# Two-layer attention block on one core: tail weights summed and scaled in slots 0 to 3, split in slots 29 to 31, O reloaded in half chunks

**Trace summary.** One profiled execution on the slowest core, in us unless ns is written; L12 is line 12 of the kernel. 1 busy time (PEld: TensorE's weight loads), 2 busy tenths in 40 slices (PEclk: granted clock), 3 DMA queues, 4 the chain that ended last, 5 costly groups with the idle time before them and its releaser, 6 DMA issues.

```text
span 568.5 us, 17917 instructions
## 1 busy us (share of the span) xinstructions
PE 524.8 (92%) x6864; PEld 369.4 (65%) x6864; DVE 444.5 (78%) x1383; ACT 467.8 (82%) x923; POOL 455.8 (80%) x446
## 2 busy tenths in 40 slices
PE   4888999999999999999999999997988998788886
PEld 3555766667666676666766676665788785546564
DVE  5877888888888888888888888877786575689822
ACT  3688989999899998999989998989873868483983
POOL 5687888888888888888888888896965956664995
PEclk9989999999999999999999999999989999999999
DMA  8522434244332432324333243358018000000001
GB/s 211 128 66 62 93 87 116 57 109 94 87 106 58 118 90 84 105 58 122 84 90 100 63 118 85 95 151 315 38 39 296 2 3 2 1 1 3 1 20 57
DMA packets 36436, 48.55 MB, mean 85 GB/s; under 512 B 10728, under 2 KB 17792, under 8 KB 36352
## 3 DMA queue, kind: packets, MB, share of 16 engines
q1 hardware_dynamic: 34240, 46.88, 30.0%
q10 hardware_dynamic: 2112, 0.54, 0.4%
HBM read 12.79 MB, written 9.44 MB: 39 GB/s over the span
## 4 chain that ended last, share of the span: by engine, by line
PE 72%; ACT 7%; POOL 7%; DVE 7%; issue 6%; DMA 1%; POOLq 0%; DVEq 0%; ACTq 0%
PE psum L561 11%; PE psum L617 10%; PE psum L618 10%; PE psum L515 6%; PE psum L599 6%; PE psum L597 6%; PE psum L517 6%; PE psum L598 6%; PE psum L516 6%; PE psum L620 2%; ACT xn L1140 2%; POOL h_lo L2096 2%; POOL rstd L1968 1%; POOL p_hlb L2103 1%; PE psum L772 1%
## 5 line engine op out<-in xcount | busy, mean ns | idle before, releaser
L2023 POOL TENSOR_TENSOR p_hl<-p,p_hl 128x512 f16<-128x512 f32 x288 | 327.6, 1161 | 51.8 <-ACT p_hl L1216 47.9
L1495 DVE CUSTOM_DVE_ANT_0 max_junk<-psum,mask_s 128x1024 bf16<-128x1024 f32 (+7 forms) x256 | 190.4, 753 | 33.7 <-issue 33.6
L1215 ACT ACTIVATE p<-psum 128x512 f32<-128x512 f32 x288 | 176.7, 614 | 15.0 <-PE psum L620 14.2
L1216 ACT ACTIVATE p_hl<-psum 128x512 f16<-128x512 f32 x288 | 178.0, 618 | 0.0
L597 PE MATMUL psum<-v_all,p_hl 128*128 128x65 f16 x1152 | 125.5, 193 | 1.7 <-POOL p_hl L2023 1.7
L617 PE MATMUL psum<-q_hl,k_hh 128*128 128x512 f16 (+3 forms) x384 | 125.6, 327 | 1.4 <-ACT p_hl L1216 1.4
L598 PE MATMUL psum<-v_all,p_hl 128*128 128x64 f16 x1152 | 125.6, 193 | 0.0
L599 PE MATMUL psum<-v_all,p_hl 128*128 128x65 f16 x1152 | 125.2, 194 | 0.0
L618 PE MATMUL psum<-q_hm,k_l 128*128 128x512 f16 (+3 forms) x384 | 122.2, 327 | 0.0
L597 PEld LDWEIGHTS psum<-v_all,p_hl 128*128 128x128 f16 x1152 | 107.6, 98 | 16.5 <-POOL p_hl L2023 1.8
L598 PEld LDWEIGHTS psum<-v_all,p_hl 128*128 128x128 f16 x1152 | 106.7, 97 | 4.9
(11 more groups left out here) (205 smaller groups left out, 1103.6 us busy)
## 6 DMA issues: line engine op xcount, KB each, us to landing
k_hh<-st_hi SPq DMA_DIRECT2D x64, 128.0 KB, 2.3
o_scratch<-o_sb SPq DMA_DIRECT2D x16, 512.0 KB, 2.6
o_in<-o_scratch SPq DMA_DIRECT2D x4, 2048.0 KB, 9.9
q_hl<-st_hi SPq DMA_DIRECT2D x32, 128.0 KB, 2.3
q_hl<-st_lo SPq DMA_DIRECT2D x32, 128.0 KB, 2.3
k_l<-st_lo SPq DMA_DIRECT2D x32, 128.0 KB, 2.3
q_hm<-st_hi SPq DMA_DIRECT2D x32, 128.0 KB, 2.3
x_sb<-in_L_attn_a_x SPq DMA_DIRECT2D x4, 256.0 KB, 4.0
```

The source lines that it names most:

```text
L1215: nc.scalar.activation(p32[:, ring_at(u, r), :], src, ACT.Exp, scale=SCALE_A).then_inc(exp_done, 1)
L1216: nc.scalar.activation(p_hl[:, u % 2, 0, BANK * r:BANK * (r + 1)], src, ACT.Exp, scale=SCALE_A).then_inc(phi_done, 1)
L1495: nc.vector.tensor_tensor_reduce(out=max_junk[:, n % 2, 0:cols], in0=max_banks(v, j, 0, cols), in1=mask_s[:, S - cols:S], scale=1.0, scala ...
L2023: nc.gpsimd.tensor_tensor(p_hl[:, u % 2, 1, cols], p32[:, ring_at(u, r), :], p_hl[:, u % 2, 0, cols], ALU.subtract)\
```

**Starting point.**

| what | us |
|---|---|
| median of three runs | 571.45 (571.4 to 573.11) |
| the profiled execution | 570.38, span 568.5 |
| TensorE busy | 524.8 (92%) |
| ScalarE busy | 467.8 (82%) |
| GpSimd busy | 455.8 (80%) |
| VectorE busy | 444.5 (78%) |

**Reference program.**

```python
x = x + attn_a(layernorm(x), Wq, Wk, Wv, bq, bk, bv, Wo, bo)   # 16 heads of 64, causal softmax, then out @ Wo + bo
x = x + ffn(layernorm(x), w1, b1, w2, b2)                      # relu(x @ w1 + b1) @ w2 + b2, width 512
x = x + attn_b(layernorm(x), W_qk, W_v, alibi_slope)           # one head of 128, ALiBi bias, causal softmax
x = x + ffn(layernorm(x), w1, b1, w2, b2)
# x is (2, 1024, 128) float32
```

**Change tried.** The sums of squares of the tail's weights (ScalarE) move from slot 30 to the start and slot 0, the matmul that adds them up over the partitions and the transposition of Wv2 from ahead of slot 31 to slot 0, and the scales from slot 31 to slots 0 to 3; the tiny operations behind the scales go from VectorE to GpSimd. The high halves of the tail's weights are made in slots 29 and 30 between exponentials and not among the block copies of the tail, Wo's in two halves, the low halves all at once ahead of slot 31. The diagonal of the output bias is made by ScalarE, not VectorE, and its matmul goes into slot 29. Wo is loaded once instead of twice, w1 and w2 at the start; they lie where the second input buffer of O goes, so that buffer's first load waits for the low halves and comes in slot 31, not 29. Each chunk of O is read in two half chunks with a semaphore each.

The bodies of moved helpers that stay as they are stand once, where they are added.

```diff
--- before.py
+++ after.py
...
+    PREP_AT = HEADS - 3
+    HIGH_AT = {(HEADS - 3, 1): 0, (HEADS - 3, 2): 1, (HEADS - 2, 0): 2, (HEADS - 2, 1): 3, (HEADS - 2, 2): 4}
...
-    bo_diag = wv2_t
...
+    raws = places[0]
...
-    places[0] = before_o
-    wo_first = sb("wo_first", [P, OB, E], F32)
-    assert places[0] <= before_o + 2 * QT * P * SIZE[F32]
-    places[0] = weights
+    places[0] = raws
...
-    assert places[0] <= staged
...
-    assert places[0] <= before_p
+    bo_diag = sb("bo_diag", [P, E], F32)
+    assert places[0] <= wv_at + OB * CT * P * SIZE[F32]
...
-        o_back = [sem("o_back0"), sem("o_back1")]
+        o_back = [[sem(f"o_back{c}_{half}") for half in range(2)] for c in range(2)]
...
-            sp.dma_start(wo_first[:, :, :], Wo.rearrange("(k p) e -> p k e", p=P)).then_inc(wo_in, 16)
+            sp.dma_start(wo_raw[:, :, :], Wo.rearrange("(k p) e -> p k e", p=P)).then_inc(wo_in, 16)
...
+            sp.dma_start(w1_raw[:, :], w1).then_inc(late_in, 16)
+            sp.dma_start(w2_raw[:, :, :], w2.rearrange("(m p) e -> p m e", p=P)).then_inc(late_in, 16)
...
-            def load_outputs(c):
+            def load_outputs(c, half):
...
-                sp.dma_start(o_in[c % 2][:, :, :, :], o_dram[PP * b:PP * (b + 1), :, t0:t0 + CT, :].rearrange("h p t n -> p h t n"))\
-                    .then_inc(o_back[c % 2], 16)
+                blocks = slice(PP // 2 * half, PP // 2 * (half + 1))
+                pairs = slice(PP * b + PP // 2 * half, PP * b + PP // 2 * (half + 1))
+                sp.dma_start(o_in[c % 2][:, blocks, :, :], o_dram[pairs, :, t0:t0 + CT, :].rearrange("h p t n -> p h t n"))\
+                    .then_inc(o_back[c % 2][half], 16)
...
             for u in range(HEADS):
...
-                    load_outputs(0)
-                if u == HEADS - 3:
-                    sp.wait_ge(piece_lo, 4 * PAIRS)
+                    load_outputs(0, 0)
+                    load_outputs(0, 1)
+                if u == HEADS - 1:
...
-                    for n in range(2):
-                        sp.wait_ge(k_moved[n], moved_by(HEADS - 2 + n))
-                        sp.wait_ge(q_moved[n], moved_by(HEADS - 2 + n))
-                    sp.dma_start(wo_raw[:, :, :], Wo.rearrange("(k p) e -> p k e", p=P)).then_inc(late_in, 16)
-                    sp.dma_start(w1_raw[:, :], w1).then_inc(late_in, 16)
-                    sp.dma_start(w2_raw[:, :, :], w2.rearrange("(m p) e -> p m e", p=P)).then_inc(late_in, 16)
-                    load_outputs(1)
+                    sp.wait_ge(wts_lo_done, 6)
+                    load_outputs(1, 0)
+                    load_outputs(1, 1)
...
-                sp.wait_ge(ot_full, OB * (c - 1))
-                load_outputs(c)
+                for half in range(2):
+                    sp.wait_ge(ot_full, OB * (c - 2) + OB // 2 * (half + 1))
+                    load_outputs(c, half)
...
             def turn_maxima(v):
...
+                if v == PREP_AT + 2:
+                    pe.wait_ge(row_made, 2)
...
-                            pe.wait_ge(bo_done, 1)
+                            pe.wait_ge(row_made, 1)
...
+                def bias_row_made():
+                    pe.wait_ge(piece_lo, pieces_after(u))
+                    pe.wait_ge(v_lo_done, units_after(u))
+                    pe.wait_ge(tail_made, 1)
+                    nc.tensor.matmul(bank(MISC)[:, 2 * P:3 * P], ones[:, :], bo_diag[:, :], start=True, stop=True).then_inc(prep_full, 1)
                 def rows():
+                    if u == PREP_AT:
+                        bias_row_made()
...
+                if u == 0:
+                    pe.wait_ge(bo_done, 1)
+                    pe.wait_ge(tail_sq, 6)
+                    nc.tensor.matmul(bank(6)[:, 3 * P:3 * P + 6], ones[:, :], tail_sums[:, :], start=True, stop=True).then_inc(prep_full, 1)
+                    nc.tensor.transpose(bank(6)[:, P:2 * P], wv2_raw[:, :], ident[:, :]).then_inc(prep_full, 1)
...
-                    last = nc.tensor.matmul(bank(6)[:, 0:1], wo_first[:, k, :], b_cols[:, 2, k:k + 1], start=(k == 0), stop=(k == OB - 1))
+                    last = nc.tensor.matmul(bank(6)[:, 0:1], wo_raw[:, k, :], b_cols[:, 2, k:k + 1], start=(k == 0), stop=(k == OB - 1))
...
             for u in range(HEADS - 1):
...
-            pe.wait_ge(mrow_done, HEADS)
-            pe.wait_ge(tail_sq, 6)
-            nc.tensor.matmul(bank(MISC)[:, 0:6], ones[:, :], tail_sums[:, :], start=True, stop=True).then_inc(prep_full, 1)
-            pe.wait_ge(small_in, 80)
-            nc.tensor.transpose(bank(MISC)[:, P:2 * P], wv2_raw[:, :], ident[:, :]).then_inc(prep_full, 1)
-            pe.wait_ge(tail_made, 1)
-            nc.tensor.matmul(bank(MISC)[:, 2 * P:3 * P], ones[:, :], bo_diag[:, :], start=True, stop=True).then_inc(prep_full, 1)
...
             def turn_block(c, blk):
...
-                if blk == 0:
-                    pe.wait_ge(o_back[c % 2], 16 * (c // 2 + 1))
+                if blk % (OB // 2) == 0:
+                    pe.wait_ge(o_back[c % 2][blk // (OB // 2)], 16 * (c // 2 + 1))
...
-                    pe.wait_ge(wts_lo_done, 1)
+                    pe.wait_ge(wts_lo_done, 2)
...
-                    pe.wait_ge(wts_lo_done, 3)
+                    pe.wait_ge(wts_lo_done, 4)
...
-                    pe.wait_ge(wts_lo_done, 4)
+                    pe.wait_ge(wts_lo_done, 5)
...
-                    pe.wait_ge(wts_lo_done, 5)
+                    pe.wait_ge(wts_lo_done, 6)
...
+            def tail_square(n):
+                if n == 0:
+                    act.wait_ge(wo_in, 16)
+                elif n == 1:
+                    act.wait_ge(small_in, 80)
+                elif n == 4:
+                    act.wait_ge(late_in, 32)
+                if n:
+                    act.wait_ge(tail_sq, n)
+                raw, col = ((wo_raw, 0), (wqk_raw, 3), (wv2_raw, 4), (b1_sb, 5), (w1_raw, 1), (w2_raw, 2))[n]
+                raw = raw[:]
+                if len(raw.shape) == 3:
+                    junk = tail_junk[:, 0:raw.shape[1], :]
+                else:
+                    junk = tail_junk[:, :, :].rearrange("p k e -> p (k e)")[:, 0:raw.shape[1]]
+                nc.scalar.activation(junk, raw, ACT.Square, accum_out=tail_sums[:, col:col + 1]).then_inc(tail_sq, 1)
...
+            tail_square(0)
...
+            for n in range(1, 4):
+                tail_square(n)
...
+            for n in range(4, 6):
+                tail_square(n)
...
+            def tail_high(n):
+                if n == 0:
+                    act.wait_ge(tail_ready, 1)
+                    act.wait_ge(row_made, 1)
+                half = OB // 2
+                hi, raw, g = ((wo_hi[:, 0:half, :], wo_raw[:, 0:half, :], 0), (wo_hi[:, half:OB, :], wo_raw[:, half:OB, :], 0),
+                              (w1_hi[:, :], w1_raw[:, :], 1), (w2_hi[:, :, :], w2_raw[:, :, :], 2),
+                              (wqk_hi[:, :], wqk_raw[:, :], 3), (wv2_hi[:, :], wv2_t[:, :], 4))[n]
+                nc.scalar.mul(hi, raw, tail_gains[:, g:g + 1]).then_inc(wts_hi_done, 1)
             def act_slot(u):
+                def tail_weights(part):
+                    if (u, part) == (HEADS - 3, 0):
+                        nc.scalar.mul(bo_diag[:, :], ident[:, :], bo_all[:, 0:1]).then_inc(tail_made, 1)
+                    if (u, part) in HIGH_AT:
+                        tail_high(HIGH_AT[u, part])
...
                 def project(half):
...
+                tail_weights(0)
...
+                tail_weights(1)
...
+                tail_weights(2)
...
-            def tail_squares():
-                act.wait_ge(small_in, 80)
-                act.wait_ge(late_in, 48)
-                for n, raw in enumerate((wo_raw, w1_raw, w2_raw, wqk_raw, wv2_raw, b1_sb)):
...
-                    nc.scalar.activation(junk, raw, ACT.Square, accum_out=tail_sums[:, n:n + 1]).then_inc(tail_sq, 1)
-            def tail_high(n):
...
-            for u in range(HEADS - 2):
+            for u in range(HEADS - 1):
...
-            exponentials(HEADS - 2, 0)
-            exponentials(HEADS - 2, 1)
-            tail_squares()
-            for r in range(2, NU):
-                exponentials(HEADS - 2, r)
+            tail_high(5)
...
             def block_high(c, blk):
...
-            tail_high(0)
...
-            tail_high(1)
-            tail_high(2)
-            tail_high(3)
...
-            tail_high(4)
...
+            def tail_norm():
+                dve.wait_ge(prep_full, 2)
+                nc.vector.tensor_scalar(tail_norms[:, :], bank(6)[:, 3 * P:3 * P + 5], float(E) * TOP_SQ, TINY_SQ, ALU.mult, ALU.add).then_inc(tail_normed, 1)
+                dve.wait_ge(tail_normed, 1)
+                nc.vector.scalar_tensor_tensor(out=tail_norms[:, 1:2], in0=bank(6)[:, 3 * P + 5:3 * P + 6], scalar=TOP_SQ, in1=tail_norms[:, 1:2],
+                                               op0=ALU.mult, op1=ALU.add).then_inc(tail_normed, 1)
```

(97 more changed lines are left out.)

**Estimate beforehand.** TensorE's last products were taken to wait on GpSimd's low halves, delayed by ScalarE's squares and the power. 571.45 - 4.6 (3.41 + 1.19) - 1 (relief) + 1 (start) = 566.85, so 567.0 us, range 563.5 to 570.5.

**Effect.** About level: a run takes 0.45% less time than it did.

The changed kernel took 568.78 us in the median (567.5 to 570.95, 16 runs) against 571.6 us (568.99 to 573.11, 16 runs): a ratio of 0.9955, 95% interval 0.9938 to 0.9972, so 2.6 us less.

A forecast was written before the change was run, and what follows sets the result against it.

The forecast's parts named there:

- The squares: Slot 30: ScalarE's squares of tail weights leave GpSimd idle 3.41 us on the path; moving them gains that.
- The power on GpSimd: Between GpSimd's low halves: the power for the tail scales, 1.19 us on the path, gained by moving it out.
- The scalings in slots 29 and 30: ScalarE scales halves of weights there, spread between exponentials; nothing charged against GpSimd, as its backlog covers it.
- The relief of VectorE and ScalarE in the tail: VectorE loses small scale operations in slot 31, ScalarE four scalings among the block copies; 1 us more gain estimated.
- The start: ScalarE's squares before value copies and slot 0's projection: pauses of 1.51 and 1.59 us absorb most of 3.8; 1 us charged.
- The late second chunk of O: Read only about 403 us, lands by 413, before its blocks near 415; half chunks help; nothing charged.

**Why the prediction was right, and which of its terms were not.**

The main cause of the measured gain is that slot 30 no longer lasts longer than its neighbours. In the kernel before, ScalarE squared the tail's weights there for 3.8 us and VectorE made the diagonal of the output bias ahead of the first maximum, 1.21 us; the slot took 13.06 us where slot 29 took 11.40. With these two alone taken out of the kernel before (the diagonal is then made by ScalarE), it took 568.16 us in the median, 2.14 us less at equal granted clock (the time that is left when what a run owes to its mean TensorE clock is taken out; plus or minus 0.26), and the whole change gives 1.97 us (plus or minus 0.22). The changed kernel gets there in two parts: in its trace slots 29 and 30 are 1.2 us shorter and slot 31, up to the end of TensorE's wait for its eighth low half, 1.0 us.

**The direction, right; the size, inside the range but too large.** The forecast was 567.0 us, with 563.5 to 570.5 as its range; 568.78 us was measured. The gain was forecast at about 4.5 us and measured at 2.6, of which 2.0 at equal clock. The forecast named ScalarE's squares, GpSimd starved behind them, and TensorE's last products behind GpSimd, and with the squares put back into slot 30 of the changed kernel, beside the scalings that stand there now, 3.2 of 3.8 us of ScalarE work came back on the time.

**The squares, 3.41 us charged: mis-sized, and one cause missed.** The forecast took GpSimd's whole pause as gain. The pause was nearly as long as ScalarE's delay, 3.8 us, but the slot was held from two sides: with only the squares taken out of the kernel before, the time at equal clock fell by 0.8 us, since the diagonal on VectorE then delayed the maxima for slot 31 and with them TensorE. The forecast never priced the diagonal's move. With both out it was 2.1 us. What the diagonal alone is worth, with the squares left in, no run shows. Nor is the price of the squares one number: 3.2 us in the changed kernel is more than squares and diagonal together gave in the kernel before. The length of a pause next to the path is not what its removal is worth.

**The power on GpSimd (the operation that makes the scales' start values), 1.19 us charged: worth nothing by itself.** It stood in the chain of waits, in the middle of a run of low halves without a pause, and looked like pure gain. Taken out in a kernel that had neither squares nor diagonal in slot 30, it moved the time by 0.1 us, within noise, because an idle time of 1.60 us opened where 0.44 us had been: the first exponentials of slot 31 come no earlier. There TensorE still ran the matmuls of the scales and the bias ahead of slot 31's scores. The step that failed is to add up terms along one chain: with the squares gone GpSimd is ahead, the wait for slot 31's exponentials ends last, and the second term is no longer on the path. What the power would cost in the changed kernel, where those matmuls are gone too, no run shows.

**The scalings in slots 29 and 30, nothing charged: nothing found; the bias row, not in the sum, cost 0.5 us.** The slots last 11.69 and 11.60 us in the changed kernel and 11.40 each in the kernel before without squares and with the diagonal on ScalarE. The traces put the difference down to the bias row, which the change moves there: its matmul takes 0.30 us of TensorE right ahead of the one that closes slot 29, and VectorE's copy of it, 0.29 us, stands ahead of slot 30's first maximum, which starts 0.2 us later behind the shift.

**The matmuls ahead of slot 31, not in the sum: the source of what slot 31 gave.** TensorE's first scores of slot 31 come 1.36 us behind the shift of the maxima and not 2.61, so they gain 1.25 us; 1.0 us is left at the wait for the eighth low half. That the 1.0 us comes from the matmuls and the wait that no longer stand ahead of the slot is read from the traces only, no run took them out alone.

**The relief of VectorE and ScalarE in the tail, 1 us estimated: not found.** The kernel before without squares and diagonal in slot 30 keeps all those operations in slot 31 and the tail and is as fast as the changed one (0.17 us less, plus or minus 0.30), though by the traces it is 0.2 us behind it at the wait for the eighth low half of slot 31. What the change takes from VectorE there it gives back beside GpSimd: the weights' low halves, six in a row ahead of slot 31, took 1.60 us for each 128x512 of w1 and w2 and 1.25 us for 128x128, and GpSimd's low halves beside them 1.32 us instead of 1.12. With the weights' low halves cut to four columns GpSimd returned to 1.12 us and 0.5 us was gained (plus or minus 0.31), although the zeros written for it cost 0.6 us in slots 4 to 8 of its trace; so my estimate of what the low halves cost in their new place is 1.1 us. By the Trainium skill, page "SBUF — State Buffer", section "Who interferes with whom", a VectorE instruction with two inputs in SBUF contends with a GpSimd instruction that reads SBUF; the trace agrees, with these durations.

**The start, 1 us charged: 0.1 to 0.2 us.** ScalarE's pauses before the value copies and before slot 0's projection took most of the squares in: of 1.51 and 1.59 us, 0.47 and 0.60 are left. The row that shifts the maxima comes at 59.82 us after and 59.70 before, and at 376.96 and 376.76.

**The late second chunk of O, nothing charged: right only with the half chunks.** The reload was issued at 409.9 us, not at about 403 as forecast, since it waits for the last of the weights' low halves. With whole chunks TensorE waited 0.8 us for that transfer and the time rose by 0.95 us at equal clock (plus or minus 0.30). The forecast had said that the half chunks help here, without a number. For chunks 2 and 3 TensorE waits in neither trace, so their halves show no gain.

So the sum came near for partly wrong reasons: 4.6 us of gain in slots 30 and 31 and 1 us behind them were charged against 1 us at the start; slots 29 to 31 gave 2.2 us in the traces, the rest nothing that was found, and the start took nearly nothing. That the result lies inside the range is owed to the range's width and, for some 0.4 us, to the clock.

**What to carry to other kernels.**

Where an engine in the chain of waits shows a pause, look at what the other engines do in the same stretch before taking its length as the gain: a second operation of a third of the length can hold the same stage, and the pause's cause taken out alone then shows only part of its length, here 0.8 of 3.4 us. Count only one term per stage along a chain, and compare the stage's length with a neighbour's that lacks the extra work: 13.06 against 11.40 us gave the 1.7 us of slot 30 at once. When small work is moved away from the end, read what it must share with where it lands, here a buffer (the late reload, 0.95 us unless halved), TensorE and VectorE around the shift of the maxima (the bias row, 0.5 us) and SBUF beside GpSimd (about 1.1 us by the estimate above). And read an experiment's own price from stages that it should leave alone: the zeros of one edit hid 0.6 of the 1.1 us that it was made to measure.

**What the runs showed of the hardware.**

A tiny VectorE operation on SBUF can take about as long as the GpSimd instruction beside it. In the kernel before without squares and with the diagonal on ScalarE, a product of two columns, 128x1, took 1.04 us beside a low half of 1.12 us that GpSimd had begun at 404.93. Not each one does: the next product, beside the same run of low halves, took 0.15 us.

```profile
405.06 1.04 DVE L1677 TENSOR_TENSOR out_scale<-tail_inv,gains_inv 128x1 f32<-128x1 f32 x1
406.03 0.15 DVE L1678 TENSOR_TENSOR out_scale<-tail_inv 128x1 f32<-128x1 f32 x1
```

With the power left out as well, GpSimd was idle at that point, and the first of the two took 0.15 us:

```profile
404.42 0.15 DVE L1677 TENSOR_TENSOR out_scale<-tail_inv,gains_inv 128x1 f32<-128x1 f32 x1
```

In the changed kernel with the weights' low halves cut to four columns, the last two of them, 128x4 each, took 1.17 and 1.19 us beside GpSimd, while GpSimd's own took 1.12 us: a narrow operation still waits, but it no longer slows GpSimd.

The mean granted clock of a run varied from 0.985 to 0.997 for one and the same kernel, worth about 4 us (573.1 to 569.2 us in the mean for the kernel before). A part of it can be seen in the traces: from 417 to 421 us the mean granted clock was 0.60 before and 0.57 after, behind a wait of TensorE for GpSimd of 1.69 and 1.79 us; with the squares put back the same wait lasted 1.79 us and the clock stayed at 1.00, so what decides it is open. From the end of that wait to the second chunk's last result it took 20.7 and 20.9 us in the two traces with the lower clock and 19.3 us in the one without. The run-to-run variation is twice the effect of the change, so a profile of each kernel alone, 570.26 against 570.38 us, would have hidden it.
